# Sigmoids in two PSUM banks, edge counts in two banks and ahead of the gathers, query copies one to a slot

### Which function is being tuned?

```python
def L0(feat, rel_emb, edge_weight, src, dst, rel_type):
    src_feat = feat[src]
    for r in range(num_rels):
        mask = (rel_type == r)[:, None]
        msg = msg + jnp.where(mask, src_feat @ rel_emb[r], 0)
    return segment_sum(msg * edge_weight[:, None], dst)

def L1(x, src, dst, W_msg, b_msg, W_att, b_att, ...):
    xs, xd = x[src], x[dst]
    att = sigmoid(xs @ W_att[:d] + xd @ W_att[d:] + b_att)
    messages = (xs @ W_msg + b_msg) * att
    aggregated = segment_sum(messages, dst)
    ...                       # GRU with x as state, then batch norm
x = _layernorm(x + L0(x, ...))
x = _layernorm(x + L1(x, ...))
```

### Which lines change?

- The sigmoid is written to PSUM (two banks taken by turns, four once the counts are done) and the multiply by the counts reads it there and writes `factors`, which has 4 slots instead of 5. Before, both wrote the same slot of `factors` in SBUF, one of 5.
- The counts of a group are made pass by pass: all 8 tiles into one bank, then all 8 into the other, four passes over two banks instead of one pass over four. The matmuls are the same. Their one-hots have 12 slots instead of 8.
- The counts have a schedule of their own: a group takes 12 slots up to turn 96 and 16 after it. So the last of the 202 groups is counted at about turn 171.
- Units get one slot in 4 up to turn 96, one in 3 up to turn 170, and one in 2 after that (before: 6 slots in 16, and one in 2 after the last turn).
- The 13 query copies of a panel go to 13 slots, one each, instead of 5, 5 and 3 to three slots; the panel counts as ready 10 slots later. The last triple and block come one turn later. The words of the edges are loaded in two halves, one for each kind of one-hot.

```diff
-FACTORS = 5
+FACTORS = 4
...
-UNIT_SLOTS = (0, 3, 5, 8, 11, 13)
 DENSE_BEGIN = 0
+HOT_SLOTS = 12
+HOT_LEAD = 6
+COPY_LAG = 2
+
+
+def count_period(turn):
+
+    return 12 if turn < 96 else 16
+
+
+def unit_period(turn):
+
+    return 4 if turn < 96 else 3 if turn < 170 else 2
+
+
+def count_schedule():
+    places, place = [], HOT_LEAD
+    for g in range(GROUPS):
+        places.append(place)
+        place += count_period(place // SLOTS)
+    return places
...
-    return min(TRIPLE * t + TRIPLE, GROUPS + 1)
+    return min(TRIPLE * t + TRIPLE, GROUPS + 2)
...
-    panel_at = [(block_turn(panel_block(k)) + 2) * SLOTS for k in range(PANELS)]
+    panel_at = [(block_turn(panel_block(k)) + 2) * SLOTS + 10 for k in range(PANELS)]
...
-        in_slot = place % SLOTS in UNIT_SLOTS if place < GROUPS * SLOTS else place % 2 == 0
+        in_slot = place >= begin_free
...
+            begin_free = place + unit_period(place // SLOTS)
...
-        SUM_BANK, COUNT_BANK, UNIT_BANK, MISC_BANK = 0, 1, 5, 7
+        SUM_BANK, COUNT_BANK, SIGMOID_BANK, UNIT_BANK, MISC_BANK = 0, 1, 3, 5, 7
...
+        count_place = count_schedule()
+        hot_at, count_at, copy_at, store_at, hot_words_at, count_end = {}, {}, {}, {}, {}, []
+        for n, begin in enumerate(count_place):
+            for t in range(group_tiles(n)):
+                hot_at.setdefault(max(begin - HOT_LEAD + t, 0), []).append((n, t))
+            for c in range(BANKS):
+                for t in range(group_tiles(n)):
+                    place = begin + (c * TILES + t) * count_period(begin // SLOTS) // (BANKS * TILES)
+                    count_at.setdefault(place, []).append((n, c, t))
+                copy_at[place + COPY_LAG] = (n, c)
+            count_end.append(place + COPY_LAG + 1)
+            store_at[count_end[n]] = n
+            if n % 2 == 0 and n >= 2 and WORD_SLOTS <= n // 2 + 3 < PAIRS:
+                hot_words_at[begin - HOT_LEAD] = n // 2 + 3
+
+        late = count_end[-1] + 1
+        sigmoid_bank = [SIGMOID_BANK + u % 2 if place < late else COUNT_BANK + u % 4
+                        for u, (place, item, b) in enumerate(units)]
...
-            earliest = (item.panel * PANEL + panel_groups(item.panel) + 1) * SLOTS
+            earliest = count_end[item.panel * PANEL + panel_groups(item.panel) - 1] + 1
...
-                    if c == 0:
-                        act.wait_ge(hot_used, g * TILES + group_tiles(g))
-                        if g >= 2:
-                            act.wait_ge(counts_stored[g % 2], 16 * (g // 2))
+                    act.wait_ge(counts_made, g * BANKS + c + 1)
+                    if c == 0 and g >= 2:
+                        act.wait_ge(counts_stored[g % 2], 16 * (g // 2))
                     cols = slice(c * BANK_COLS, c * BANK_COLS + bank_width(c))
-                    nc.scalar.activation(counts_out[:, g % 2, cols], psum[:, COUNT_BANK + c, 0:bank_width(c)],
+                    nc.scalar.activation(counts_out[:, g % 2, cols], psum[:, COUNT_BANK + c % 2, 0:bank_width(c)],
...
+                def copy_query(k, i):
+                    if i >= panel_groups(k):
+                        return
+                    g = k * PANEL + i
+                    act.wait_ge(misc_made, MISC["queries", k] + 1)
+                    low = act.value_load(base_row[0:1, g:g + 1], min_val=max(0, STEP_NODES * g - LOW_SLACK),
+                                         max_val=min(NODES - 1, STEP_NODES * g + HIGH_SLACK))
+                    last = nc.scalar.activation(query_w[:, g * WINDOW:(g + 1) * WINDOW],
+                                                psum[:, MISC_BANK, bass.ds(low - panel_low(k), WINDOW)], ACT.Copy)
+                    if i == panel_groups(k) - 1:
...
-                    if u >= FACTORS:
-                        act.wait_ge(factors_used, u - FACTORS + 1)
-                    nc.scalar.activation(factors[:, u % FACTORS, 0:panel_groups(k) * WINDOW], query_w[:, panel_cols(k)],
+                    before = last_of(sigmoid_bank, u)
+                    if before is not None:
+                        act.wait_ge(factors_made, before + 1)
+                    if units[u][0] >= late:
+                        act.wait_ge(counts_copied, GROUPS * BANKS)
+                    nc.scalar.activation(psum[:, sigmoid_bank[u], 0:panel_groups(k) * WINDOW], query_w[:, panel_cols(k)],
...
-                        if s in (8, 10, 12, 14) and g < GROUPS:
-                            copy_counts(g, (s - 8) // 2)
+                        if g * SLOTS + s in copy_at:
+                            copy_counts(*copy_at[g * SLOTS + s])
...
-                        if s in (13, 14, 15) and TURN_BLOCK.get(g - 1) in BLOCK_PANEL:
-                            copy_queries(BLOCK_PANEL[TURN_BLOCK[g - 1]], 5 * (s - 13), 5 * (s - 12))
+                        if s >= 13 and TURN_BLOCK.get(g - 1) in BLOCK_PANEL:
+                            copy_query(BLOCK_PANEL[TURN_BLOCK[g - 1]], s - 13)
+                        if s < 10 and TURN_BLOCK.get(g - 2) in BLOCK_PANEL:
+                            copy_query(BLOCK_PANEL[TURN_BLOCK[g - 2]], s + 3)
...
-                def count_tile(g, t):
-                    pe.wait_ge(hot_made, g * TILES + t + 1)
-                    for c in range(BANKS):
-                        if t == 0 and g > 0:
-                            pe.wait_ge(counts_copied, BANKS * (g - 1) + c + 1)
-                        blocks = min(BANK_BLOCKS, BLOCKS - c * BANK_BLOCKS)
-                        to = psum[:, COUNT_BANK + c, 0:BANK_COLS].rearrange("p (h w) -> p h w", h=BANK_BLOCKS)
-                        width = TILE_WIDTH[t]
-                        keys = slice(c * BANK_BLOCKS * width, (c * BANK_BLOCKS + blocks) * width)
-                        last = nc.tensor.matmul(
-                            to[:, 0:blocks, TILE_START[t]:TILE_START[t] + width], lo_hot[:, t, :],
-                            key_hot[:, t, keys].rearrange("p (h w) -> p h w", h=blocks),
-                            start=(t == 0), stop=(t == group_tiles(g) - 1), skip_group_check=True)
-                    last.then_inc(hot_used, 1)
+                def count_tile(g, c, t):
+
+                    blocks = min(BANK_BLOCKS, BLOCKS - c * BANK_BLOCKS)
+                    to = psum[:, COUNT_BANK + c % 2, 0:BANK_COLS].rearrange("p (h w) -> p h w", h=BANK_BLOCKS)
+                    slot = (g * TILES + t) % HOT_SLOTS
+                    width = TILE_WIDTH[t]
+                    keys = slice(c * BANK_BLOCKS * width, (c * BANK_BLOCKS + blocks) * width)
+                    if t == 0 and g * BANKS + c >= 2:
+                        pe.wait_ge(counts_copied, g * BANKS + c - 1)
+                    if c == 0:
+                        pe.wait_ge(hot_made, g * TILES + t + 1)
+                    last = nc.tensor.matmul(
+                        to[:, 0:blocks, TILE_START[t]:TILE_START[t] + width], lo_hot[:, slot, :],
+                        key_hot[:, slot, keys].rearrange("p (h w) -> p h w", h=blocks),
+                        start=(t == 0), stop=(t == group_tiles(g) - 1), skip_group_check=True)
+                    if t == group_tiles(g) - 1:
+                        last.then_inc(counts_made, 1)
+                    elif c == BANKS - 1:
+                        last.then_inc(hot_used, 1)
...
                 def hot_tile(n, t):
-                    if n > 0:
-                        dve.wait_ge(hot_used, (n - 1) * TILES + t + 1)
+                    tile, pair = n * TILES + t, n // 2
+                    slot = tile % HOT_SLOTS
+                    of_pair = pair_words(n, hot_words, 2)
+                    if tile % PAIR_TILES == 0 and pair >= WORD_SLOTS:
+                        dve.wait_ge(hot_words_here[pair % WORD_SLOTS], 16 * (pair // WORD_SLOTS))
+                    if tile >= HOT_SLOTS:
+                        before = tile - HOT_SLOTS
+                        if before % TILES == TILES - 1:
+                            dve.wait_ge(counts_made, (before // TILES + 1) * BANKS)
+                        else:
+                            dve.wait_ge(hot_used, before // TILES * (TILES - 1) + before % TILES + 1)
                     cols = slice(0, BLOCKS * TILE_WIDTH[t])
-                    v.tensor_scalar(key_hot[:, t, cols], key_iota[:, cols], word(n, 2, t), None, ALU.is_equal)
-                    v.tensor_scalar(lo_hot[:, t, :], key_iota[:, 0:P], word(n, 3, t), None, ALU.is_equal)\
+                    v.tensor_scalar(key_hot[:, slot, cols], key_iota[:, cols], word(of_pair, n, 0, t), None, ALU.is_equal)
+                    v.tensor_scalar(lo_hot[:, slot, :], key_iota[:, 0:P], word(of_pair, n, 1, t), None, ALU.is_equal)\
                      .then_inc(hot_made, 1)
...
                     dve.wait_ge(sigmoids_made, u + 1)
+                    if u >= FACTORS:
+                        dve.wait_ge(factors_used, u - FACTORS + 1)
                     factor = factors[:, u % FACTORS, 0:n * WINDOW].rearrange("p (g w) -> p g w", g=n)
```

(95 more changed lines are left out.)

### Where does the old version spend its time?

One profiled execution on the slowest core, in us unless ns is written; L12 is line 12 of the kernel. 1 busy time (PEld: TensorE's weight loads), 2 busy tenths in 40 slices (PEclk: granted clock), 3 DMA queues, 4 the chain that ended last, 5 costly groups with the idle time before them and its releaser, 6 DMA issues.

```text
span 2458.4 us, 41915 instructions
## 1 busy us (share of the span) xinstructions
PE 1993.2 (81%) x13511; PEld 1521.7 (62%) x13511; DVE 1928.9 (78%) x6602; ACT 1186.6 (48%) x2424; POOL 1631.7 (66%) x1621
## 2 busy tenths in 40 slices
PE   2767667677687878788798989889899898989996
PEld 2666666666566666666666666666666665645555
DVE  6866666667686878787698898989899898967766
ACT  2322323233343535354364655555565666668645
POOL 4777777777777777777777777777777777700000
PEclk9887788888898989898899999999999999999998
DMA  5534433434344444545455565655656556545401
GB/s 115 160 100 111 115 109 107 117 105 135 105 129 129 125 138 129 136 130 146 122 136 160 139 165 148 154 157 150 173 147 178 153 147 170 166 107 134 114 1 53
DMA packets 397222, 320.48 MB, mean 130 GB/s; under 512 B 233917, under 2 KB 344209, under 8 KB 396374
## 3 DMA queue, kind: packets, MB, share of 16 engines
q1 hardware_dynamic: 341526, 209.33, 30.0%
q0 software_dynamic: 51584, 105.75, 17.2%
q10 hardware_dynamic: 3892, 2.71, 0.5%
HBM read 214.17 MB, written 103.47 MB: 129 GB/s over the span
## 4 chain that ended last, share of the span: by engine, by line
POOL 35%; PE 26%; issue 14%; DVE 13%; ACT 6%; ACTq 3%; DMA 1%; POOLq 0%; DVEq 0%; SPq 0%
POOL space L672 35%; PE psum L1028 12%; PE psum L956 4%; DVE factors L1319 4%; DVE space L1299 3%; PE psum L972 2%; DVE space L1300 2%; PE psum L986 2%; ACTq L764 2%; DVE space L1292 2%; ACT factors L778 2%; PE psum L1132 1%; DVE wide L1331 1%; ACT wide L766 1%; PE psum L1069 1%
## 5 line engine op out<-in xcount | busy, mean ns | idle before, releaser
L672 POOL DMA_INDIRECT space<-in_x,index x1612 | 1630.2, 1011 | 520.1 <-issue 482.7
L1028 PE MATMUL psum<-factors,messages 128*128 128x481 f32 (+1 forms) x1568 | 775.6, 591 | 70.9 <-DVE factors L1319 66.9
L972 PEld LDWEIGHTS psum<-space 128*128 128x128 f32 x3224 | 497.4, 221 | 405.1 <-DMA space<-in_x,index 259.9
L972 PE MATMUL psum<-space 128*128 128x112 f32 (+4 forms) x3224 | 521.1, 307 | 242.8 <-DMA space<-in_x,index 236.8
L956 PEld LDWEIGHTS psum<-space 128*128 128x128 f16 x6448 | 529.9, 108 | 227.6 <-issue 153.0
L956 PE MATMUL psum<-space 128*128 128x182 f16 (+9 forms) x6448 | 606.9, 250 | 43.2 <-ACT space L747 37.5
L747 ACT ACTIVATE space<-psum 128x481 f16<-128x481 f32 (+1 forms) x808 | 414.9, 549 | 463.5 <-PE psum L956 463.5
L1299 DVE TENSOR_SCALAR space<-key_iota,words 128x686 f16<-128x686 f16 (+4 forms) x1548 | 593.2, 383 | 53.8 <-PE psum L956 52.0
L1319 DVE TENSOR_TENSOR factors<-factors,counts_in 128x481 f32<-128x481 f32 (+1 forms) x784 | 490.6, 637 | 179.9 <-ACT factors L778 178.8
L778 ACT ACTIVATE factors<-wide,messages 128x481 f32<-128x481 f32 (+1 forms) x784 | 512.0, 680 | 18.3 <-PE psum L1028 12.4
L1292 DVE TENSOR_SCALAR space<-iota,words 128x112 f32<-128x112 f32 (+4 forms) x1548 | 468.5, 354 | 56.9 <-PE psum L972 51.5
(11 more groups left out here) (152 smaller groups left out, 897.5 us busy)
## 6 DMA issues: line engine op xcount, KB each, us to landing
count_table<-space SPq DMA_DIRECT2D x202, 453.2 KB
counts_in<-count_table SPq DMA_DIRECT2D x50, 841.8 KB
space<-in_x,index POOLq DMA_INDIRECT x1612
counts_in<-count_table SPq DMA_DIRECT2D x68, 360.8 KB
counts_in<-count_table SPq DMA_DIRECT2D x20, 481.0 KB
counts_in<-count_table SPq DMA_DIRECT2D x12, 601.2 KB
counts_in<-count_table SPq DMA_DIRECT2D x5, 721.5 KB
counts_in<-count_table SPq DMA_DIRECT2D x7, 453.2 KB
```

Source lines behind the costliest of these rows:

```text
L672: pool.indirect_dma_start(out=gathered[:, s, t, :], out_offset=None, in_=x, in_offset=bass.IndirectOffsetOnAxis(ap=index[:, tile:tile + 1] ...
L972: nc.tensor.matmul(to[:, :, TILE_START[t]:TILE_START[t] + width], gathered[:, s, t, :], select[:, n % SELECT_SLOTS, 0:RELS * width].rearra ...
L1028: nc.tensor.matmul(psum[:, UNIT_BANK + item.index % 2, 0:n], messages[:, b * MSG:b * MSG + FEAT], factors[:, u % FACTORS, 0:n], start=(b = ...
```

### How fast was the old version?

| | us |
|---|---|
| time, median of 3 runs | 2465.73 (2465.47 to 2465.8) |
| profiled execution, its own time | 2460.15 |
| its span in the profile | 2458.4 |
| PE busy | 1993.2 (81%) |
| DVE busy | 1928.9 (78%) |
| ACT busy | 1186.6 (48%) |
| POOL busy | 1631.7 (66%) |
| DVE, one-hot of the keys, L1299, x1548 | 593.2, mean 383 ns |
| DVE, one-hot of the low bits, L1300, x1548 | 431.2, mean 279 ns |
| DVE, sigmoid times counts, L1319, x784 | 490.6, mean 637 ns |
| ACT, sigmoid, L778, x784 | 512.0, mean 680 ns |
| PE, unit product, L1028, two records to a unit, x1568 | 775.6, mean 591 ns |

### What was expected?

GpSimd's gathers were taken to set the pace up to about 2150 us, with the gain behind them: 2465.7 - 25 = 2441 us, about 3 us of that given back and a few perhaps returned; 8 in 10 between 2422 and 2462.

### Did it help?

Change in run time: -2.3%.

| | before | after |
|---|---|---|
| time, median of 4 runs | 2465.6 (2464.82 to 2465.8) | 2409.62 (2408.82 to 2411.09) |
| ratio, 95% interval | | 0.9774 [0.9757, 0.9791] |
| span of the profiled execution | 2458.4 | 2408.3 |
| last gather ends | 2152.6 | 2138.8 |
| merge of the windows begins | 2310.5 | 2260.9 |

In the profiled executions the spans differ by 50.1 us: 13.8 in front of the end of the last gather, 35.8 between there and the merge, 0.5 behind it. (Most of the other 6 us is the distance between the profiled execution of before, 2460.15 us, and its median.)

The account below looks back on a forecast made before the run.

Parts of the forecast that it names:

- The gathers are left alone: GpSimd's sweep up to about 2150 us: 1612 gathers at 1011 ns stay unchanged, so it ends within some 10 us.
- Units moved: Late sweep: of 49 units left behind, about 34 move in front of 2150 us, at 0.75 us each, 25 us less.
- 25 less 3 us in all: Behind the last gather: 25 us less from moved units, about 3 us back for the last chain one turn later.
- The forecast of a slower kernel: Up to turn 96 more one-hots fill VectorE, late selects delay gathers: 40 us less 22 gained, 2484 us; slower 0.11.

### Why was the prediction wrong?

The forecast was 25 us of gain, and 56 came. Of the 31 us between, 13.8 lie in the sweep, where the forecast let nothing change, 10.8 in the stretch behind the last gather, and most of the rest in the distance between profiled execution and median.

**"The gathers are left alone" was the step that failed.** The forecast took their rate before, 1011 ns and 0.3 us of issue for each of 1612, as a property of GpSimd, and let the sweep end where it did. A part of it was the work of another engine. Where VectorE multiplied the sigmoid by the counts with both inputs in SBUF, a gather beside it took 1102 ns on average late in the sweep, and 942 where neither multiply nor one-hots ran; with the sigmoid in PSUM the first figure is 945. A gather is held only near its start: one that started inside such multiplies ended 0.82 us after the last of them. Over the launch the gathers became 38.8 us shorter; 25.1 of these went into longer idle time before them, mostly waits for TensorE, and 13.8 came out at the last gather. The hint was in the windows before: as units a turn grew, a gather grew from 153.37 / 154 = 996 ns at 800 to 1000 us to 154.29 / 150 = 1029 ns at 1800 to 2000.

**The main cause of the 56 us is that counts and units moved ahead of the last gather while the gathers beside them became shorter and not longer.** The last gather ends 13.8 us earlier with 30 units more done in front of it, and the stretch behind it is 35.8 us shorter. With the sigmoid back in SBUF and every move kept, the stretch behind the last gather was as short as after (120.6 against 122.1 us), but the gathers took 1045 ns each, the last one ended at 2206.8 instead of 2138.8 us, and the launch took 2471.6 us: no gain at all. The moves are the other half. With counts every 16 slots it took 2490.8 us, with the old unit slots 2453.6, with both 2526.0. That last kernel with the sigmoid in SBUF as well took 2553.2, so without the moves the sigmoid's place is worth 27 us, and with them 62. The parts are not a sum: undone one at a time they cost 62, 81 and 44 us, and the query copies in three slots 46, of a change that gained 56.

**Why that is so.** The counts in passes over two banks free the banks for the sigmoid. With the passes, the spread copies and the small moves that go with them, but without new schedules or the sigmoid in PSUM, the kernel took 2553.2 us, 89 more than the one before beside it, and 50.5 of its 76.8 us of waits for TensorE fell between 1600 and 2100 us. That the passes are the costly part of these is argued from TensorE's waits for one-hots (53.9 us there, none before) and not shown alone. Shorter gathers help only as far as TensorE keeps up. Counts ahead take load off its late turns (without that the gathers wait 101.2 us for it, with it 38.6), and copies one to a slot keep ScalarE from starving it (74.5 us of waits in three slots, though there the units' slots moved a little too). The forecast gave these parts no price of their own in the sweep, beyond a warning that early one-hots might fill VectorE.

**Units moved: right in number, a little dear in price.** 34 were forecast to move ahead of the last gather, 30 did (171.5 left before, 141.5 after). With the old unit slots alone put back 29.5 units more are left and the stretch to the merge is 19.5 us longer, 0.66 us a unit, where the forecast had 0.75, and 25 less 3 us in all.

**The stretch behind the gathers: a term was missing.** It is 35.8 us shorter, not 22. With the old unit slots and the counts still ahead, about as many units are left as before (171), and it takes 141.6 us instead of 157.9, 16.3 less. With the counts every 16 slots and the new unit slots, 158 units are left, 16.5 more than after, and it takes 27.4 us more, of which 16.5 x 0.66 = 11 are the units' and 16 are not. So some 16 us come from last turns that hold no counts.

**The forecast of a slower kernel didn't happen.** VectorE was to be busy 188 of 200 us at 800 to 1000 us; it was 177.5, and the gathers there ran at 154 in 200 us as before. The gathers did wait, but for TensorE, later (27.0 us from 1600 to 1800), and by less than the 38.8 us by which they had become shorter.

### What carries over to other kernels?

When one engine sets the pace, ask what its instruction time is made of before taking it as fixed: compare its mean from a quiet stretch with one from a busy stretch, and sort single instructions by what runs beside them. Where GpSimd issues gathers, keep VectorE's elementwise work from having both inputs in SBUF when a gather starts, for instance by letting the engine in front write to PSUM. And where a change puts several parts into a balanced pipeline, undo them one at a time: here each of the four that were undone was worth 44 to 81 us in the company of the others, and the change without its new schedules made the kernel 62 us slower than it had been.

### What did the runs show of the hardware that was not expected?

- A gather of 128 rows takes 0.94 us on GpSimd alone, plus 0.30 us of issue. Beside multiplies with two SBUF inputs it averaged 1234 ns, and 2.36 us when it started inside four in a row; beside the same multiply with one input in PSUM 945 ns.
- Only the start of a gather is held: one that had a multiply with two SBUF inputs running 0.12 us after its start ended 0.82 us after the run of multiplies, and one with at least 0.4 us of such multiplies, none in its first 0.2 us, took 945 ns (before, from 1200 us on; 86 and 30 gathers). The multiplies weren't held by gathers: those of 481 columns took 649 ns where they began more than 0.2 us into a gather, and 651 where no gather ran (before, 267 and 55 of them).
- The f16 one-hots lengthen gathers too, by less: 998 ns for gathers with at least 0.4 us of one-hots and under 0.05 us of multiply beside them, 941 ns with neither (after, 1200 to 1800 us). The Trainium skill's GPSIMD Engine Reference, section "Key points", names both kinds of VectorE instruction as ones that contend with GpSimd, those in a 2-port mode and those with two SBUF inputs; the traces agree for the second with the 1234 ns above, and for the one-hots show 57 ns without saying in which mode they run.
- The multiply is not faster or slower for reading PSUM: 637 ns in both kernels.
